# A graph attention layer: eight successive tokens and three successive weight rows in a partition

### What does this kernel compute?

```python
B, N, D, H = 8, 1024, 384, 12         # one batch a core, HD = 32
h = maximum(layernorm(x), 0)          # N x D
q, k, v = (split_heads(h @ W + b) for W, b in ((Wq, bq), (Wk, bk), (Wv, bv)))
scores = q @ k.T / sqrt(HD) + beta * adj
scores = where(adj > 0, scores, -9e15)
out = x + merge_heads(softmax(scores) @ v)
```

### What does the change do?

Token 8 p + t now lies in partition p of tile t, and row 3 p + c of a weight in partition p of chunk c. Rows of x, out and each weight that share a partition are successive in memory. The transposes of the normalised x take every third column; the masks read `adj` rows with a step of eight. x comes in three DMAs for six, each of Wk, Wq and Wv in one. All four first tiles are normalised before the first is split; seven dummy products after the second tile become two; the four transposes all stand ahead of the first projection. All low parts of Wk are made on GpSimd, none on VectorE. GpSimd's two mask passes run one after the other.

```diff
-WARM_AFTER = (0, 7)
-X_TILES = ((0, 1), (1, 2), (2, 3), (3, TPH), (TPH, 6), (6, NT))
+WARM_AFTER = 2
+X_TILES = ((0, 2), (2, TPH), (TPH, NT))
-    x_t = x.rearrange("(t p) d -> p t d", p=P)
+    x_t, out_t, adj_t_rows = (a.rearrange("(p t) d -> p t d", t=NT) for a in (x, out, adj))
+        def by_key(a):
+            return a[:].rearrange("p (k t) -> p t k", t=NT)
+        def by_tile(a):
+            return a[:].rearrange("p (t k) -> p t k", t=NT)
 # SyncE
-            def load_w(i, src, ld, n):
-                cols = slice(P * W_PIECES[n][0], P * W_PIECES[n][1])
-                sp.dma_start(w_raw[i][:, :, cols], src.rearrange("(c p) n -> p c n", p=P)[:, :, cols]).then_inc(ld, DMA)
-            for i in range(4):
-                load_x(i)
-            load_w(0, Wk, wk_ld[0], 0)
-            load_w(1, Wq, wq_ld[0], 0)
+            def load_w(i, src, ld):
+                sp.dma_start(w_raw[i][:], src.rearrange("(p c) n -> p c n", c=KC)).then_inc(ld, DMA)
+            load_x(0)
+            load_x(1)
+            load_w(0, Wk, wk_ld)
+            load_w(1, Wq, wq_ld)
             ...
-            load_x(4)
-            load_x(5)
-            load_w(0, Wk, wk_ld[1], 1)
-            load_w(1, Wq, wq_ld[1], 1)
-            sp.dma_start(w_raw[2][:], Wv.rearrange("(c p) n -> p c n", p=P)).then_inc(wv_ld, DMA)
+            load_x(2)
+            load_w(2, Wv, wv_ld)
             ...
-                sp.dma_start(adj_early[t][:], adj[P * t:P * (t + 1), :]).then_inc(adj_early_ld, DMA)
+                sp.dma_start(adj_early[t][:], adj_t_rows[:, t, :]).then_inc(adj_early_ld, DMA)
-                return a[PAIR * P * pair:PAIR * P * (pair + 1), :].rearrange("(s p) d -> p s d", p=P)
+                return a[:, PAIR * pair:PAIR * (pair + 1), :]
 # GpSimd
+            pool.wait_ge(xn_done, TPH)
+            for c in range(KC):
+                pool.wait_ge(wk_hi, piece(c) + 1)
+                cols = slice(P * c, P * (c + 1))
+                nc.gpsimd.tensor_tensor(wk[:, 1, :, cols].bitcast(f32r), w_raw[0][:, :, cols], wk[:, 0, :, cols],
+                                        ALU.subtract).then_inc(wk_lo, 1)
             invert_std(2)
-            pool.wait_ge(wk_hi, len(W_PIECES))
-            pool.wait_ge(xn_done, NT)
-            ...
-                nc.gpsimd.tensor_scalar(m[:], adj_t[:], 0.0, MASKED, ALU.is_le, ALU.mult).then_inc(m_part, 1)
+                nc.gpsimd.tensor_scalar(by_tile(m), by_key(adj_t), 0.0, MASKED, ALU.is_le, ALU.mult).then_inc(m_part, 1)
+                pool.wait_ge(m_part, 2 * (t - DVE_MASKS) + 1)
                 ...
-                nc.gpsimd.tensor_tensor(m[:], m[:], adj_t[:], ALU.add).then_inc(m_done, 1)
+                nc.gpsimd.tensor_tensor(by_tile(m), by_tile(m), by_key(adj_t), ALU.add).then_inc(m_done, 1)
 # ScalarE
             split_h(3)
             split_wq(0)
+            split_wk(1)
             stage_high(0)
-            split_wk(1)
+            split_wq(1)
             stage_high(1)
-            split_wq(1)
             stage_high(2)
 # VectorE
-                nc.vector.tensor_scalar(mask[t][:], adj_early[t][:], 0.0, MASKED, ALU.is_le, ALU.mult).then_inc(m_set, 1)
+                nc.vector.tensor_scalar(by_tile(mask[t]), by_key(adj_early[t]), 0.0, MASKED, ALU.is_le, ALU.mult).then_inc(m_set, 1)
                 ...
-                nc.vector.scalar_tensor_tensor(mask[t][:], adj_early[t][:], nbeta[:, 0:1], mask[t][:],
+                nc.vector.scalar_tensor_tensor(by_tile(mask[t]), by_key(adj_early[t]), nbeta[:, 0:1], by_tile(mask[t]),
                                                ALU.mult, ALU.add).then_inc(m_done, 1)
                 moments(i)
-                if i == 0:
-                    normalise(0)
-                    normalise(1)
-            split_h(0)
-            split_h(1)
-            normalise(2)
-            normalise(3)
-            split_wk(0)
-            split_h(2)
-            split_h(3)
+            for t in range(TPH):
+                normalise(t)
+            for t in range(TPH):
+                split_h(t)
             ...
-            statistics(4)
-            statistics(5)
             split_wq(0)
-            statistics(6)
-            statistics(7)
+            for t in range(TPH, NT):
+                statistics(t)
             moments(2)
-            split_wk(1)
-            for t in range(TPH, NT):
-                normalise(t)
             split_wq(1)
             stage_low(0)
             for t in range(TPH, NT):
+                normalise(t)
+            stage_low(1)
+            for t in range(TPH, NT):
                 split_h(t)
-            stage_low(1)
 # TensorE
                     last = nc.tensor.transpose(ps_h[t % 4][:, 0, P * c:P * (c + 1)],
-                                               xb[:, t, P * c:P * (c + 1)], ident[:])
+                                               xb[:, t, :].rearrange("p (n c) -> p c n", c=KC)[:, c], ident[:])
             for t in range(FIRST_TILES):
                 turn_h(t)
-                warm(WARM_AFTER[t])
+            warm(WARM_AFTER)
+            for t in range(FIRST_TILES, TPH):
+                turn_h(t)
             for n in LOW_LAST[:-1]:
                 project_first(n, slice(0, FIRST_TILES))
-            for t in range(FIRST_TILES, TPH):
-                turn_h(t)
             turn_biases()
```

More of the change, by code:

```diff
@@ L231, in gnn_layer_kernel @@
         x_ld = [sem(f"x_ld{i}") for i in range(len(X_TILES))]
-        wk_ld, wq_ld = ([sem(f"{n}_ld{i}") for i in range(len(W_PIECES))] for n in ("wk", "wq"))
-        wv_ld = sem("wv_ld")
+        wk_ld, wq_ld, wv_ld = (sem(f"{n}_ld") for n in ("wk", "wq", "wv"))
         b_ld, bv_ld, beta_ld = sem("b_ld"), sem("bv_ld"), sem("beta_ld")
@@ L244, in gnn_layer_kernel @@
         h_hi, h_lo = sem("h_hi"), sem("h_lo")
-        wk_hi, wk_lo, wk_last_lo = sem("wk_hi"), sem("wk_lo"), sem("wk_last_lo")
+        wk_hi, wk_lo = sem("wk_hi"), sem("wk_lo")
         wq_hi, wq_lo = sem("wq_hi"), sem("wq_lo")
@@ L333, in _ @@
                     sp.wait_ge(out_st, DMA * pair)
-                sp.dma_start(x_res[:], rows(x, pair)).then_inc(xr_ld, DMA)
+                sp.dma_start(x_res[:], rows(x_t, pair)).then_inc(xr_ld, DMA)
                 if pair == 1:
@@ L344, in _ @@
                     sp.wait_ge(res_done, GROUPS - 1)
-                    sp.dma_start(rows(out, pair)[:, :, 0:D - P], x_res[:, :, 0:D - P]).then_inc(out_st, DMA)
+                    sp.dma_start(rows(out_t, pair)[:, :, 0:D - P], x_res[:, :, 0:D - P]).then_inc(out_st, DMA)
                     for s in range(PAIR):
                         sp.wait_ge(last_res_done, s + 1)
-                        sp.dma_start(rows(out, pair)[:, s, D - P:D], x_res[:, s, D - P:D]).then_inc(out_st, DMA)
+                        sp.dma_start(rows(out_t, pair)[:, s, D - P:D], x_res[:, s, D - P:D]).then_inc(out_st, DMA)
                 else:
                     sp.wait_ge(res_done, NG * (pair + 1))
-                    sp.dma_start(rows(out, pair), x_res[:]).then_inc(out_st, DMA)
+                    sp.dma_start(rows(out_t, pair), x_res[:]).then_inc(out_st, DMA)
             sp.wait_ge(out_st, DMA * (PAIRS + PAIR))
@@ L362, in load_adj @@
             def load_adj(t):
-                pool.dma_start(adj_t[:], adj[P * t:P * (t + 1), :]).then_inc(adj_ld, DMA)
+                pool.dma_start(adj_t[:], adj_t_rows[:, t, :]).then_inc(adj_ld, DMA)
             def invert_std(i):
@@ L371, in _ @@
             invert_std(1)
-            invert_std(2)
-            pool.wait_ge(wk_hi, len(W_PIECES))
-            pool.wait_ge(xn_done, NT)
-            cols = slice(P * (KC - 1), P * KC)
-            nc.gpsimd.tensor_tensor(wk[:, 1, :, cols].bitcast(f32r), w_raw[0][:, :, cols], wk[:, 0, :, cols],
-                                    ALU.subtract).then_inc(wk_last_lo, 1)
+            pool.wait_ge(xn_done, TPH)
[4 more added lines that the diff above has]
+                                        ALU.subtract).then_inc(wk_lo, 1)
+            invert_std(2)
             load_adj(DVE_MASKS)
@@ L384, in _ @@
                 if c == 0:
-                    pool.wait_ge(wk_lo, KC - 1)
-                    pool.wait_ge(wk_last_lo, 1)
+                    pool.wait_ge(wk_lo, KC)
                     pool.wait_ge(wq_lo, KC)
@@ L432, in split_wk @@
                 cols = slice(P * W_PIECES[n][0], P * W_PIECES[n][1])
-                act.wait_ge(wk_ld[n], DMA)
+                act.wait_ge(wk_ld, DMA)
                 nc.scalar.copy(wk[:, 0, :, cols].bitcast(f32r), w_raw[0][:, :, cols]).then_inc(wk_hi, 1)
@@ L437, in split_wq @@
                 cols = slice(P * W_PIECES[n][0], P * W_PIECES[n][1])
-                act.wait_ge(wq_ld[n], DMA)
+                act.wait_ge(wq_ld, DMA)
                 nc.scalar.activation(wq[:, 0, :, cols].bitcast(f32r), w_raw[1][:, :, cols], ACT.Copy,
@@ L579, in stage_low @@
                                                ALU.add, ALU.subtract).then_inc(kq_lo, 1)
[L581 to L585, removed]
```

(4 more changed lines are left out.)

### Where does the old version spend its time?

The page is one execution under the profiler, slowest core; times in us unless marked ns, Lnnn a source line. Parts: engine busy times, 40 slices in busy tenths (PEclk is TensorE's granted clock), DMA queues, the critical chain, the costliest instruction groups (busy, mean ns, idle before and its releaser), DMA issues.

```text
span 240.9 us, 5516 instructions; the slowest of 8 cores (238.6 to 240.9 us)
## 1 busy us (share of the span) xinstructions
PE 232.6 (97%) x2068; PEld 184.1 (76%) x2068; DVE 209.3 (87%) x382; ACT 179.9 (75%) x329; POOL 83.7 (35%) x72
## 2 busy tenths in 40 slices
PE   7989998989999999999999999999999999999995
PEld 7867898978767777787778877788776877778773
DVE  2878973659999999999999999999999999999952
ACT  2356320467988898888988899888988889888861
POOL 1113699959400015959300097761010010100101
PEclk9999999999999999999999999999999999999999
DMA  5994499996600000030436531004000000120001
GB/s 127 255 311 156 101 250 252 218 248 168 157 32 0 3 0 4 1 90 0 151 106 136 143 83 59 34 0 131 3 0 5 0 3 0 65 69 0 3 4 65
DMA packets 11478, 20.67 MB, mean 86 GB/s; under 512 B 1974, under 2 KB 7356, under 8 KB 11452
## 3 DMA queue, kind: packets, MB, share of 16 engines
q1 hardware_dynamic: 9820, 15.61, 24.4%
q0 software_dynamic: 1632, 4.72, 6.8%
HBM read 9.31 MB, written 1.57 MB: 45 GB/s over the span
## 4 chain that ended last, share of the span: by engine, by line
PE 91%; DMA 4%; SPq 2%; issue 1%; DVE 1%; ACT 0%; DVEq 0%
PE ps_t L868 36%; PE ps_s L846 20%; PE ps_o L885 17%; PE ps_s L797 6%; DMA w_raw<-in_L_gnn_Wk 4%; PE ps_o L826 3%; PE ps_t L826 3%; PE ps_o L797 3%; PE ps_s L897 2%; PE ps_t L910 1%; SPq L288 1%; PE ps_t L764 0%; SPq L292 0%; ACT wk L434 0%; SPq L299 0%
## 5 line engine op out<-in xcount | busy, mean ns | idle before, releaser
L488 ACT ACTIVATE prob<-prob,nmax 128x1024 f32<-128x1024 f32 x96 | 110.5, 1153 | 14.8 <-DVE nmax L664 14.8
L664 DVE CUSTOM_DVE_ANT_0 prob<-ps_s,mask 128x1024 f32<-128x1024 f32 x96 | 115.1, 1218 | 0.7
L868 PEld LDWEIGHTS ps_t<-ident,prob 128*128 128x128 f32 x768 | 88.0, 140 | 19.3 <-ACT prob L488 8.2
L868 PE MATMUL ps_t<-ident,prob 128*128 128x128 f32 x768 | 100.6, 274 | 0.0
L678 DVE COPY pT<-ps_t 128x512 f32<-128x512 f32 x96 | 63.9, 685 | 9.9 <-PE ps_t L868 9.9
L846 PE MATMUL ps_s<-ks,qs 96*128 96x512 f32 x192 | 68.7, 439 | 2.6 <-DVE nmax L664 2.0
L500 ACT COPY pT<-ps_t 128x512 f32<-128x512 f32 x96 | 53.5, 581 | 18.1 <-PE ps_t L868 18.1
L399 POOL TENSOR_TENSOR x_res<-o_sb,x_res 128x256 f32<-128x256 f32 x11 | 8.1, 738 | 110.0 <-DVE o_sb L693 110.0
L885 PE MATMUL ps_o<-pT,v 128*32 128x256 f32 x704 | 42.5, 382 | 0.0
L885 PEld LDWEIGHTS ps_o<-pT,v 128*32 128x32 f32 x704 | 20.6, 109 | 19.2 <-DVE pT L678 4.0
L846 PEld LDWEIGHTS ps_s<-ks,qs 96*128 96x128 f32 x192 | 29.0, 190 | 5.4 <-DVE nmax L664 4.4
(11 more groups left out here) (69 smaller groups left out, 154.8 us busy)
## 6 DMA issues: line engine op xcount, KB each, us to landing
ks<-k_stage SPq DMA_DIRECT2D x36, 128.0 KB, 4.3
adj_t<-in_adj POOLq DMA_DIRECT2D x6, 512.0 KB, 4.4
qs<-xb SPq DMA_DIRECT2D x12, 192.0 KB, 3.1
qs<-xb POOLq DMA_DIRECT2D x24, 64.0 KB, 4.1
x_res<-in_x SPq DMA_DIRECT2D x4, 384.0 KB, 3.3
out<-x_res SPq DMA_DIRECT2D x3, 384.0 KB, 2.4
mask<-in_adj SPq DMA_DIRECT2D x2, 512.0 KB, 9.9
xb<-in_x SPq DMA_DIRECT2D x4, 192.0 KB, 4.0
```

Of the source, the lines that this page charges most:

```text
L488: nc.scalar.activation(p[:], p[:], ACT.Exp, bias=nmax[pair % 2][:, s, h:h + 1], scale=-1.0, accum_out=rsum[pair % 2][:, s, h:h + 1]).then_ ...
L664: nc.vector.tensor_tensor_reduce(out=prob[u % P_SLOTS][:], in0=ps_s[:, b:b + 2, :], in1=mask[t % (2 * PAIR)][:].rearrange("p (a n) -> p a ...
L868: last = nc.tensor.transpose(ps_t[T_BANK[u, half]][:, 0, P * k:P * (k + 1)], prob[u % P_SLOTS][:, cols], ident[:])
```

### What were the times without the change?

| | before |
|---|---|
| median of three runs | 241.58 us |
| the profiled execution's own time | 242.77 us |
| its span (slowest core; all cores 238.6 to 240.9) | 240.9 us |
| TensorE busy | 232.6 us (97%) |
| VectorE, ScalarE, GpSimd busy | 209.3, 179.9, 83.7 us |
| TensorE busy from 41.5 to 236 us of the span | 192.51 of 194.5 us |
| granted TensorE clock, each slice | 9 tenths or more |

### What happened to the run time?

Run time went up by 1.2%.

The changed kernel takes 244.71 us (median of four runs, 244.2 to 244.97) against 241.55 us for the kernel before in the same comparison: 3.16 us slower, ratio 1.0125 with a 95% interval of 1.009 to 1.016. It was forecast to be faster, at 240.5 us.

What follows compares the result with a forecast made beforehand. TensorE, busy 97% of the span, was taken to bound the kernel, so only the prologue could move the end. The vanished 1.0 us wait and a slightly earlier K block gave 1.0 to 1.1 us less: 240.5 us, range 239.0 to 243.0.

Steps and rivals of the forecast that it cites:

- an earlier end of the first K block: Prologue, TensorE: tiles 2 and 3 already transposed, so the first K block ends at about 13.4 us against 13.5.
- The masks may cost VectorE 0.4 us each on the 0.69 us pass, off TensorE's path.: VectorE's stepped masks: 0.4 us more each on the 0.69 us pass, harmless because VectorE has slack behind the V products.
- The second wait should vanish: minus 1.0 us.: Prologue, 15.75 us: TensorE's 1.00 us idle for the second piece of Wk goes, as Wk comes whole and early.
- The first transpose at about 8.1 us, the first projection at 10.2, the first K block ends at 13.4.: Prologue, TensorE: statistics of tiles 2 and 3 delay the first projection 0.5 us, yet the K block ends at 13.4 against 13.5.
- The strongest way to slower: Prologue: TensorE, left idle with five fewer dummy products, keeps its early pace; about 3 us net more, 243.5 us.
- GpSimd's masks have tens of us: GpSimd's mask passes: tens of us to spare; no cost entered in the sum.
- the low parts of Wk come before they are wanted: Low parts of Wk, made on GpSimd: ready before they are wanted; no cost entered in the sum.

### Why was the prediction wrong?

The forecast of 240.5 us was the old time less 1.0 us for a wait that should vanish and up to 0.1 us for an earlier end of the first K block; the masks' step and the idle time ahead of the first transposes stood in it at nothing.

**The main cause** of the 3.16 us is two costs of the prologue. VectorE's four early mask passes over 128x1024 values, read with a step of eight, took 6.79 us for 3.93 and held up TensorE by 1.46 us on every core: with the step alone taken out the kernel took 243.22 us, 1.49 us less. And TensorE, idle for 1.9 to 2.5 us before its first transposes on six of the eight cores of the profiled execution, fell to 1.2 GHz there: with six more dummy products alone the kernel took 243.57 us, 1.14 us less. Both edits together gave 242.24 us, 2.47 us less. Of the 0.8 us then left over the kernel before, about half went when the second half of x came in two DMAs again instead of one (241.77 us, and no wait for it any more); the other 0.4 us stays open.

**"The masks may cost VectorE 0.4 us each on the 0.69 us pass, off TensorE's path."** This step failed, in size and in place. The pass grew by 0.5 us, about as said, though no row stood behind the 0.4; but the second pass of each mask, with two sources and the same step, was left out, and grew by 0.9 us: 2.86 us in all against 0.8 forecast. The slack was not measured either. It was to be read in the kernel before, where VectorE waits for TensorE ahead of the first V block and TensorE starts the third some time after (core 7):

```profile
34.69 0.56 DVE L595 TENSOR_TENSOR v<-ps_o,b_v 128x384 f32<-128x384 f32 x1 [0.18 <-PE ps_o L826]
...
35.98 1.72 PE L826 MATMUL ps_o<-wv,hT 128*128 128x384 f32 x9
```

VectorE's wait of 0.18 us and the 0.73 us from the end of that eviction (35.25 us) to the third product make 0.9 us of slack, an estimate from these rows: enough for the forecast's 0.8 us, and not for 2.86. The page "SBUF — State Buffer" of the Trainium skill (section "Door 1: The DMA port swizzle", note on cachelines) says that a stride is free for up to four fp32 values. The trace agrees that a step of eight is not free, and only it gives the price.

**"The second wait should vanish: minus 1.0 us."** It vanished, where it was. The profile read was that of the slowest core of one execution, whose own time, 242.77 us, lay 1.2 us above the median; the 1.00 us that TensorE idled behind the second piece of Wk was that core's, whose span is 240.9 us. The executions of the kernel before near the median, 241.27 to 241.47 us, have no core over 239.5 us. In the profiled execution itself six of eight cores had no such wait, as core 2's TensorE timeline before shows:

```profile
13.25 2.23 PE L797 MATMUL ps_s<-hT,wq 128*128 128x512 f32 x9
15.31 2.20 PE L797 MATMUL ps_s<-hT,wk 128*128 128x512 f32 x9
```

So most of the gain was hardly there to be had at the median; no trace of a median execution shows it directly. In its place came a new wait: Wk whole and early puts the second half of x, now one DMA, behind Wk and Wq, with 1.94 us of statistics behind its landing. In the run with the masks' step taken out and six more dummy products it landed at 14.4 to 15.3 us on five cores, and TensorE waited 0.2 to 0.8 us for it there.

**"The first transpose at about 8.1 us, the first projection at 10.2, the first K block ends at 13.4."** Right on the earliest core, where the clock held: 8.23, 10.21 and 13.17 us. On the six cores that lost the clock tiles 2 and 3 of x were there later (VectorE began their statistics at 6.66 to 7.44 us against 6.35 on that core), the transposes started at up to 9.32 us, and the clock fell. Nor did the first K block end earlier than before, as the sum had it: with the masks' step taken out, more dummy products and x in two DMAs, all at the full clock, the first block of Q behind it still started 0.46 us later on the mean of the cores than before the change.

**The strongest way to slower**, that TensorE left idle works on at its early pace and the kernel takes 243.5 us, was named, kept out of the sum (all that is slower by over 0.5% had a chance of 0.20), and is what happened on six cores. Its condition was there to be read: four tiles' statistics ahead of the first transpose, behind dummy products that end at 7 us, leave a gap of over 1 us even by the forecast's own 8.1 us. Its size was put at 3 us net; it measured 1.14 us in the kernel's time and 1.2 to 1.3 us on a core of the changed kernel, where the clock was back at 2.4 GHz by 14 us. With the masks beside it the total still came to more than 243.5 us, so that the forecast's slower case came near the measured time in part by luck: the masks are not in it.

**"GpSimd's masks have tens of us", "the low parts of Wk come before they are wanted".** Both held: from the first wait of the 96 units that all cores have to the end it is 187.3 to 187.8 us before and 187.3 to 187.4 us after, and TensorE never waits for Wk in the changed kernel's profile.

### What carries over to other kernels?

A layout that makes DMA runs longer hands its step to whoever reads the tile next: price every pass that takes the step, two-source ones too, and measure the slack of that engine at its next hand-over before calling it off the path. When dummy products bridge a wait, they belong to the wait's length: change what TensorE waits for, and count them anew, on the core that waits longest. Before a wait is booked as a gain, look whether the other cores and a run at the median time have it; and where the program waits for a DMA as a whole, one larger DMA puts all work on its data behind the last landing, as here 1.94 us of statistics.

### What did the runs show of the hardware?

- A step of 32 bytes on one fp32 source of VectorE, contiguous on the write side, made a 128x1024 pass 1.7 times as long: 0.69 to 1.15 us with one source, 1.28 to 2.20 us with two. On GpSimd the same step made the passes 1.3 times as long, 3640 to 4786 ns and 2387 to 2995 ns. "GPSIMD Engine Reference" of the Trainium skill (section 7, "Performance pitfalls for Q7 kernels") gives 50% more per element for kernels that read with steps over 8 bytes; for the built-in passes here it is less.
- The fall of the clock is no sharp function of the idle time. In one execution cores kept 2.4 GHz after 1.25 and 1.73 us and lost it after 1.89 to 2.48 us; in others they kept it after 1.98 and 2.23 us, and one lost it after 1.59 us. "TensorE: Matmul & The Clock Gate" of the Trainium skill (What's actually happening) says that the default is the throttled state and activity releases it; the traces agree: on core 3 the granted clock is 0.50 from 10.5 to 13.5 us, after the idle time, and 1.00 again from 14 to 16 us, while TensorE works without a gap.
- In the first 7 us the granted clock reads 1.00 while 24 dummy records take 5.43 us, 226 ns each, against 124 ns each for 14 later ones of the kernel before (1.73 us): over that stretch the column is no proof of the clock. Why the early records are slower is not shown.
- With the longer runs the loads moved only a little faster: on the eight cores 312 to 337 GB/s from 10 to 14 us, against 244 to 302 before. What else was in flight then differs too, so the gain is not shown to be the runs' alone.
